# A vision tower on one core: four engines take the stages of four batches in other lists

### Which function is being tuned?

```python
h = tokens(x)                       # 16x16 patches, four shifted projections, ln with gain and bias
h = h + rope_attn_block(ln(h))      # 8 heads, rope, softmax, Wo, ln, relu MLP 128-512-128, ln
h = h + tril_mlp(ln(h))             # two 128x128 lower triangles, gelu between
h = h + diff_attn(ln(h))            # softmax(q1 k1) - lam * softmax(q2 k2), group norm, out_w
# the last block:
x1 = layernorm(h, ln1_g, ln1_b)
p = softmax(einsum('bqhd,bkhd->bhqk', x1 @ wq, x1 @ wk) * dh ** -0.5)
x = h_ln + einsum('bhqk,bkhd->bqhd', p, x1 @ wv) @ wo
x2 = layernorm(x, ln2_g, ln2_b)     # router: 64 experts, top 2, capacity 72
buf = zeros(E, C, H).at[ef, posc].add(tok)
y = einsum('ecf,efh->ech', gelu(einsum('ech,ehf->ecf', buf, w1) + b1), w2) + b2
return h_all + x + combine(y, gates)
```

### What does the change do?

The four lists are replaced. Entries that emitted nothing are gone, and the remaining entries stand in another order. The diff is cut to the stretch about batch 3's last attention and the lists' heads; the rest changes in the same way.

```diff
     "pe": """
-    tok_z:0 tok_shift:0 tok_z:1 tok_shift:1 tok_turn:0 tok_z:2 tok_turn:1 tok_shift:2 tok_norm_a:0 tok_z:3
...
-    dif_scores2:3 dif_flip:2 dif_v:3 dif_pv:2 moe_qk:0 gn_sum:2 gn_center:2 dif_sums2:3 moe_turn:1 gn_var:2
-    moe_scores:0 dif_sums:3 moe_sums:0 moe_qk:1 moe_scores:1 dif_mix:3 gn_apply:2 dif_out:2 dif_flip:3 moe_v:0
-    dif_pv:3 moe_flip:0 moe_norm_a:2 gn_sum:3 moe_sums:1 moe_v:1 moe_pv:0 gn_center:3 moe_norm_b:2 moe_turn:2
-    gn_var:3 moe_qk:2 gn_apply:3 moe_out:0 rt_norm_a:0 moe_scores:2 moe_flip:1 dif_out:3 moe_pv:1 rt_norm_b:0
-    rt_turn:0 moe_out:1 rt_logits:0 moe_sums:2 rt_gate:0 moe_norm_a:3 moe_v:2 moe_flip:2 moe_pv:2 moe_norm_b:3
-    rt_norm_a:1 rt_count:0 rt_norm_b:1 moe_out:2 moe_turn:3 rt_norm_a:2 rt_turn:1 rt_logits:1 moe_qk:3 rt_gate:1
-    moe_scores:3 rt_norm_b:2 moe_sums:3 rt_count:1 rt_turn:2 rt_logits:2 moe_v:3 moe_flip:3 moe_pv:3 moe_out:3
-    rt_gate:2 rt_count:2 rt_norm_a:3 rt_norm_b:3 rt_turn:3 rt_logits:3 rt_gate:3 rt_count:3
+    tok_z:0 tok_shift:0 tok_turn:0 tok_z:1 tok_shift:1 tok_z:2 tok_turn:1 tok_shift:2 tok_z:3 tok_turn:2 src_turn:0
...
+    moe_turn:0 dif_scores2:3 dif_out:1 moe_qk:0 dif_v:3 dif_pv:2 moe_scores:0 moe_v:0 moe_turn:1 gn_sum:2
+    dif_flip:3 gn_var:2 dif_pv:3 moe_qk:1 gn_sum:3 dif_out:2 gn_var:3 moe_v:1 moe_scores:1 dif_out:3 moe_flip:0
+    moe_turn:2 moe_pv:0 moe_out:0 moe_qk:2 moe_flip:1 moe_scores:2 moe_pv:1 moe_turn:3 rt_turn:0 moe_out:1 moe_qk:3
+    rt_logits:0 moe_v:2 moe_scores:3 moe_flip:2 rt_count:0 moe_pv:2 rt_turn:1 moe_out:2 rt_logits:1 moe_v:3
+    rt_count:1 moe_flip:3 rt_turn:2 moe_pv:3 moe_out:3 rt_logits:2 rt_count:2 rt_turn:3 rt_logits:3 rt_count:3
     """,
     "dve": """
...
-    gn_center:2 dif_mix:3 gn_var:2 gn_rstd:2 moe_qk:0 moe_scores:0 dif_flip:3 gn_apply:2 moe_v:0 dif_out:2
-    moe_turn:1 moe_norm_a:2 moe_qk:1 dif_pv:3 moe_scores:1 moe_sums:0 gn_sum:3 moe_sums:1 moe_flip:0 moe_pv:0
-    moe_v:1 moe_norm_b:2 gn_center:3 moe_turn:2 gn_var:3 gn_rstd:3 moe_out:0 moe_flip:1 moe_qk:2 rt_norm_a:0
-    gn_apply:3 moe_scores:2 dif_out:3 rt_norm_b:0 moe_pv:1 moe_norm_a:3 moe_norm_b:3 moe_sums:2 moe_v:2 rt_turn:0
-    moe_flip:2 moe_out:1 rt_logits:0 rt_norm_a:1 rt_gate:0 rt_norm_b:1 moe_turn:3 rt_count:0 moe_qk:3 moe_pv:2
-    rt_turn:1 moe_out:2 rt_logits:1 rt_norm_a:2 rt_gate:1 moe_scores:3 rt_norm_b:2 rt_count:1 moe_sums:3 rt_turn:2
-    rt_logits:2 moe_flip:3 moe_v:3 rt_gate:2 moe_pv:3 moe_out:3 rt_norm_a:3 rt_norm_b:3 rt_turn:3
-    rt_count:2 rt_logits:3 rt_gate:3 rt_count:3
...
+    gn_center:2 gn_var:2 gn_rstd:2 moe_scores:0 gn_sum:3 gn_apply:2 gn_center:3 gn_var:3 dif_out:2 gn_rstd:3
+    moe_norm_a:2 moe_sums:0 gn_apply:3 moe_scores:1 dif_out:3 moe_norm_a:3 moe_sums:1 moe_out:0 rt_norm_a:0
+    moe_scores:2 moe_out:1 rt_norm_a:1 moe_sums:2 rt_logits:0 rt_gate:0 moe_scores:3 rt_count:0 moe_out:2
+    rt_norm_a:2 rt_logits:1 moe_sums:3 rt_gate:1 rt_count:1 moe_out:3 rt_norm_a:3 rt_logits:2 rt_gate:2 rt_count:2
+    rt_logits:3 rt_gate:3 rt_count:3
     """,
```

More of the change, by code:

```diff
@@ L191 @@
-    dif_qk:2 dif_sums:1 gn_var:0 dif_scores:2 gn_apply:0 gn_rstd:2 dif_norm_b:3 dif_scores2:2 dif_mix:1 dif_out:0
-    dif_flip:1 moe_norm_a:0 dif_pv:1 gn_sum:1 dif_sums:2 dif_turn:3 gn_center:1 gn_var:1 moe_norm_b:0 dif_qk:3
-    dif_scores:3 gn_rstd:3 gn_apply:1 dif_v:2 dif_out:1 dif_sums2:2 dif_mix:2 moe_norm_a:1 moe_turn:0 moe_norm_b:1
-    dif_scores2:3 dif_flip:2 dif_v:3 dif_pv:2 moe_qk:0 gn_sum:2 gn_center:2 dif_sums2:3 moe_turn:1 gn_var:2
-    moe_scores:0 dif_sums:3 moe_sums:0 moe_qk:1 moe_scores:1 dif_mix:3 gn_apply:2 dif_out:2 dif_flip:3 moe_v:0
@@ L201 @@
-    rt_gate:2 rt_count:2 rt_norm_a:3 rt_norm_b:3 rt_turn:3 rt_logits:3 rt_gate:3 rt_count:3
+    tok_z:0 tok_shift:0 tok_turn:0 tok_z:1 tok_shift:1 tok_z:2 tok_turn:1 tok_shift:2 tok_z:3 tok_turn:2 src_turn:0
+    rope_qk:0 tok_shift:3 tok_turn:3 src_turn:1 rope_v:0 rope_scores:0 rope_qk:1 src_turn:2 rope_v:1 rope_qk:2
+    rope_flip:0 rope_scores:1 rope_pv:0 rope_out:0 rope_v:2 src_turn:3 rope_scores:2 rope_qk:3 rope_flip:1
+    x1_turn:0 rope_pv:1 rope_out:1 net_in:0 rope_scores:3 net_out:0 rope_flip:2 x1_turn:1 rope_pv:2 net_in:1
@@ new lines @@
+    rope_out:2 rope_v:3 rope_flip:3 net_out:1 rope_pv:3 x1_turn:2 rope_out:3 net_in:2 mix_turn:0 net_out:2 mix_in:0
+    x1_turn:3 mix_out:0 net_in:3 net_out:3 mix_turn:1 mix_in:1 dif_turn:0 mix_out:1 dif_qk:0 dif_scores:0 dif_v:0
+    mix_turn:2 mix_in:2 dif_scores2:0 mix_turn:3 mix_out:2 dif_turn:1 mix_in:3 dif_qk:1 mix_out:3 dif_scores:1
+    dif_flip:0 dif_pv:0 dif_scores2:1 dif_turn:2 gn_sum:0 dif_v:1 dif_qk:2 dif_scores:2 gn_var:0 dif_flip:1
+    dif_scores2:2 dif_out:0 dif_turn:3 dif_pv:1 dif_v:2 gn_sum:1 dif_qk:3 dif_scores:3 gn_var:1 dif_flip:2
@@ L203 @@
     """,
     "act": """
[L205 to L229, removed]
@@ L230 @@
-    rt_turn:3 rt_logits:3 rt_gate:3 rt_count:3
+    tok_z:0 tok_turn:0 tok_z:1 tok_norm_b:0 tok_z:2 tok_turn:1 src_norm_b:0 tok_z:3 tok_norm_b:1 src_turn:0
+    tok_turn:2 tok_norm_b:2 src_norm_b:1 tok_turn:3 rope_qk:0 src_turn:1 rope_v:0 src_norm_b:2 src_turn:2
+    rope_scores:0 tok_norm_b:3 rope_v:1 rope_qk:1 rope_flip:0 rope_pv:0 rope_qk:2 src_norm_b:3 rope_scores:1
+    src_turn:3 rope_v:2 x1_norm_b:0 rope_flip:1 rope_qk:3 rope_pv:1 x1_turn:0 rope_scores:2 net_in:0 x1_norm_b:1
+    rope_flip:2 x1_turn:1 rope_pv:2 rope_scores:3 net_in:1 x2_norm_b:0 rope_v:3 rope_flip:3 x1_norm_b:2 rope_pv:3
@@ new lines @@
+    x1_turn:2 mix_norm_b:0 net_in:2 mix_turn:0 x2_norm_b:1 x1_norm_b:3 mix_in:0 x1_turn:3 net_in:3 mix_norm_b:1
+    x2_norm_b:2 dif_norm_b:0 mix_turn:1 mix_in:1 dif_turn:0 x2_norm_b:3 dif_qk:0 mix_norm_b:2 dif_v:0 mix_turn:2
+    mix_norm_b:3 dif_norm_b:1 mix_in:2 dif_scores:0 mix_turn:3 dif_turn:1 dif_scores2:0 mix_in:3 dif_qk:1
+    dif_flip:0 dif_norm_b:2 dif_pv:0 dif_scores:1 gn_center:0 dif_turn:2 dif_scores2:1 dif_v:1 dif_norm_b:3
+    dif_qk:2 dif_flip:1 gn_apply:0 dif_scores:2 dif_pv:1 dif_scores2:2 dif_turn:3 dif_v:2 gn_center:1 dif_qk:3
@@ new lines @@
+    moe_norm_b:0 dif_flip:2 gn_apply:1 dif_scores:3 moe_turn:0 moe_qk:0 dif_scores2:3 dif_v:3 dif_pv:2 moe_norm_b:1
+    moe_v:0 moe_turn:1 gn_center:2 dif_flip:3 dif_pv:3 gn_apply:2 gn_center:3 moe_qk:1 moe_scores:0 gn_apply:3
+    moe_v:1 moe_norm_b:2 moe_flip:0 moe_scores:1 moe_pv:0 moe_turn:2 moe_norm_b:3 moe_qk:2 moe_flip:1 rt_norm_b:0
+    moe_pv:1 moe_turn:3 moe_scores:2 rt_turn:0 moe_qk:3 rt_logits:0 rt_gate:0 moe_v:2 rt_norm_b:1 moe_flip:2
+    moe_pv:2 rt_turn:1 moe_scores:3 rt_logits:1 rt_gate:1 moe_v:3 rt_norm_b:2 moe_flip:3 rt_turn:2 moe_pv:3
@@ L231 @@
+    rt_logits:2 rt_gate:2 rt_norm_b:3 rt_turn:3 rt_logits:3 rt_gate:3
     """,
     "dve": """
[L233 to L241, removed]
@@ L242 @@
-    x1_turn:3 mix_in:0 mix_norm_a:1 mix_norm_b:1 net_in:3 mix_out:0 x2_norm_a:2 x1_affine:3 dif_norm_a:0 net_out:3
-    x2_norm_a:3 mix_turn:1 mix_in:1 x2_norm_b:2 dif_norm_b:0 x2_norm_b:3 dif_turn:0 mix_out:1 dif_qk:0 mix_norm_a:2
-    dif_scores:0 dif_norm_a:1 mix_norm_b:2 mix_turn:2 mix_norm_a:3 mix_norm_b:3 dif_v:0 dif_norm_b:1 mix_in:2
-    dif_turn:1 dif_scores2:0 dif_sums:0 dif_sums2:0 mix_out:2 mix_turn:3 dif_mix:0 mix_in:3 dif_qk:1 mix_out:3
-    dif_scores:1 dif_flip:0 dif_norm_a:2 dif_pv:0 dif_scores2:1 dif_norm_a:3 dif_norm_b:2 gn_sum:0 dif_sums:1
@@ L247 @@
-    gn_center:0 dif_v:1 dif_sums2:1 gn_var:0 dif_norm_b:3 gn_rstd:0 dif_turn:2 dif_qk:2 dif_mix:1 dif_scores:2
-    gn_apply:0 dif_turn:3 dif_scores2:2 dif_flip:1 dif_out:0 dif_sums:2 dif_qk:3 dif_pv:1 gn_sum:1 moe_norm_a:0
-    gn_center:1 gn_var:1 gn_rstd:1 moe_norm_b:0 dif_sums2:2 dif_mix:2 dif_v:2 dif_flip:2 dif_pv:2 gn_apply:1 dif_v:3
-    dif_scores:3 dif_out:1 moe_norm_a:1 dif_scores2:3 dif_sums:3 moe_norm_b:1 dif_sums2:3 gn_sum:2 moe_turn:0
-    gn_center:2 dif_mix:3 gn_var:2 gn_rstd:2 moe_qk:0 moe_scores:0 dif_flip:3 gn_apply:2 moe_v:0 dif_out:2
@@ L257 @@
-    rt_logits:2 moe_flip:3 moe_v:3 rt_gate:2 moe_pv:3 moe_out:3 rt_norm_a:3 rt_norm_b:3 rt_turn:3
-    rt_count:2 rt_logits:3 rt_gate:3 rt_count:3
+    tok_shift:0 tok_norm_a:0 tok_shift:1 src_norm_a:0 tok_norm_a:1 tok_shift:2 tok_norm_a:2 src_norm_a:1 rope_qk:0
+    tok_shift:3 tok_norm_a:3 src_norm_a:2 rope_scores:0 rope_qk:1 rope_sums:0 rope_qk:2 src_norm_a:3 rope_scores:1
+    rope_out:0 x1_norm_a:0 rope_sums:1 rope_qk:3 rope_scores:2 rope_out:1 x1_norm_a:1 rope_sums:2 net_out:0
+    rope_scores:3 x2_norm_a:0 rope_sums:3 rope_out:2 x1_norm_a:2 x2_norm_b:0 mix_norm_a:0 net_out:1 rope_out:3
@@ new lines @@
+    x2_norm_a:1 x1_norm_a:3 net_out:2 x2_norm_b:1 mix_norm_a:1 mix_out:0 x2_norm_a:2 dif_norm_a:0 net_out:3
+    x2_norm_a:3 x2_norm_b:2 x2_norm_b:3 mix_out:1 mix_norm_a:2 mix_norm_a:3 dif_norm_a:1 dif_scores:0 dif_scores2:0
+    mix_out:2 dif_sums:0 dif_sums2:0 dif_mix:0 mix_out:3 dif_norm_a:2 dif_scores:1 dif_norm_a:3 gn_sum:0
+    dif_scores2:1 gn_center:0 dif_sums:1 dif_sums2:1 gn_var:0 dif_mix:1 gn_rstd:0 dif_scores:2 gn_apply:0
```

(31 more changed lines are left out.)

9 lines of the change are left out of this document (7 added, 2 removed).

### What does the profiler show before the change?

The page is one execution under the profiler, slowest core; times in us unless marked ns, Lnnn a source line. Parts: engine busy times, 40 slices in busy tenths (PEclk is TensorE's granted clock), DMA queues, the critical chain, the costliest instruction groups (busy, mean ns, idle before and its releaser), DMA issues.

```text
span 420.9 us, 10393 instructions
## 1 busy us (share of the span) xinstructions
PE 329.6 (78%) x3936; PEld 283.9 (67%) x3936; DVE 233.6 (56%) x615; ACT 223.2 (53%) x640; POOL 200.1 (48%) x312
## 2 busy tenths in 40 slices
PE   8858767888859558876978666369999899999960
PEld 6646556776546446654767545259999899999950
DVE  1475886744397967887558675453333333333324
ACT  2346657776686645585476743300454555555530
POOL 3177586568640131622214656562255455555550
PEclk9998999999688765596689856557999999999995
...
GB/s 280 374 404 258 116 21 96 2 2 1 2 2 2 2 2 2 0 4 0 3 2 2 11 19 18 6 11 116 205 310 301 282 319 318 321 314 316 142 12 168
DMA packets 21235, 50.14 MB, mean 119 GB/s; under 512 B 4116, under 2 KB 10340, under 8 KB 21058
## 3 DMA queue, kind: packets, MB, share of 16 engines
...
## 4 chain that ended last, share of the span: by engine, by line
PE 56%; DVE 16%; ACT 11%; POOL 6%; issue 5%; DMA 3%; SPq 1%; another core or an unknown queue 0%; POOLq 0%; DVEq 0%
PE bank L762 35%; PE scores L762 17%; ACT work L1063 5%; DVE mx L1292 3%; DVE work L1301 2%; DVE stats L1229 2%; POOL rstd L647 2%; DMA work<-in_patches 2%; ACT norm L1063 2%; PE bank L771 1%; PE bank L837 1%; ACT src L1063 1%; ACT xT L1063 1%; PE bank L1005 1%; DVE sm L1310 1%
## 5 line engine op out<-in xcount | busy, mean ns | idle before, releaser
L1063 ACT ACTIVATE work<-scores,b1T 128x72 f32<-128x72 f32 x256 | 61.2, 322 | 69.9 <-PE scores L762 65.9
L762 PE MATMUL bank<-ring,work 128*72 128x128 f32 x512 | 97.2, 274 | 0.0
L762 PE MATMUL scores<-work,ring 128*128 128x72 f32 x512 | 89.1, 258 | 1.3 <-DVE work L1435 1.1
L754 POOL DMA_INDIRECT expert_rows<-work,put_u x64 | 59.8, 935 | 63.0 <-issue 43.6
L762 PEld LDWEIGHTS scores<-work,ring 128*128 128x128 f32 x512 | 76.9, 191 | 1.7 <-DVE work L1435 1.2
L1063 ACT ACTIVATE work<-bank 128x288 f32<-128x288 f32 (+2 forms) x136 | 47.4, 375 | 52.4 <-PE bank L762 35.0
L1461 DVE TENSOR_SCALAR work<-bank,work 72x128 f32<-72x128 f32 x64 | 22.2, 347 | 70.5 <-issue 46.8
L762 PEld LDWEIGHTS bank<-ring,work 128*72 128x72 f32 x512 | 53.8, 145 | 0.2 <-ACT work L1063 0.2
L645 POOL TENSOR_SCALAR rstd<-mv 96x3 f32<-96x3 f32 x32 | 9.5, 296 | 71.2 <-DVE mv L1232 70.1
L762 PE MATMUL bank<-xTp,wT 128*128 128x288 f32 x80 | 36.6, 614 | 4.5 <-ACT xTp L1063 2.6
L762 PE MATMUL bank<-wT,xTp 128*128 128x128 f32 x192 | 29.4, 317 | 2.7 <-ACT work L1063 2.7
...
## 6 DMA issues: line engine op xcount, KB each, us to landing
...
expert_rows<-work,put_u POOLq DMA_INDIRECT x64
```

What stands on the lines that cost most here:

```text
L754: pool.indirect_dma_start(out=ytok[:, :], out_offset=bass.IndirectOffsetOnAxis(ap=put_u[:, e:e + 1], axis=0), in_=ys[0:CAP, e % NY, :], in ...
L762: return nc.tensor.matmul(o, a, b, start=start, stop=stop)
L1063: return nc.scalar.activation(o, i, f, **kw)
```

### How long did it take before?

| | |
|---|---|
| time, median of 3 | 419.59 us (417.38 to 420.24) |
| span of the profiled execution | 420.9 us |
| PE busy | 329.6 us (78%) |
| DVE busy | 233.6 us (56%) |
| ACT busy | 223.2 us (53%) |
| POOL busy | 200.1 us (48%) |
| mean granted TensorE clock | 0.844 |

### What happened to the run time?

Change in run time: -3.9%.

The kernel after takes 402.3 us (median of 4 runs, 401.59 to 402.63) beside 418.75 us before: ratio 0.961, 95% interval 0.958 to 0.964, so 16.4 us less. The forecast was 412.6 us in a range of 404 to 421.

A forecast was written before the change was run, and what follows sets the result against it. Before the experts no engine is full; each takes its list in order, so the loss is waiting for the batch at hand. 419.6 - 5 (end waits) - 2 (150 to 175 us) = 412.6 us, range 404 to 421.

The forecast's parts named there:

- The experts are fixed: From 291 us on: PE busy 113.8 of 130 us with the same instructions, so this part was taken as unchanged.
- Of the less dense stretch from 150 to 175 us another 2: Before the experts, PE busy 18.3 and DVE 17.6 of 25 us: the new order was to save 2 us.
- Of the waits at the end, 5 us recovered: End before the experts: of DVE's 7.4 us of waits for batch 3's scores and output projection, 5 us saved.
- counter-case: Last chain before the experts: moe_sums:3 waits on DVE behind other entries, 4 us more, 423.6 us; slower by over 1%: 0.15.

### Why was the prediction right in its direction and wrong in its size?

The forecast took 7 us off: 5 of DVE's waits for batch 3 at the end, and 2 for all the rest. The measured difference is 16.4 us (419 to 402).

**The main cause.** Only the order of the four lists changed, and it decides how long engines wait for each other before the experts start. The new order cuts that time with the same work on every engine: the first expert starts at 274.8 us instead of 294.7 in the profiles (the old kernel's profiled execution was about 4 us slower than its median), and the 125 us behind it stay. Most of the gain arises before the end. With the new lists kept up to about 195 us and the old order behind them, the kernel took 407.1 us; with the old order up to there and only the end new, 417.9 us. So the first two thirds carry about 12 of the 16.4 us. With extra matmuls that keep the TensorE clock up, the new order is still worth 13 us, of which about 9 lie in the first two thirds and 4 to 5 in the end. So most of the gain isn't the clock's; that the missing 3 us come through the clock is likely but not shown, since they are hardly more than the intervals.

**"The experts are fixed": right.** From the first expert's transpose to the end it is 126.2 us before and 125.1 us after.

**"Of the less dense stretch from 150 to 175 us another 2": this is the step that failed.** It was the forecast's only term for everything before the end, sized from one window, and it stands against 12 us measured. New up to about 90 us alone gives 1.2% (5.2 us), new from 90 to 195 us alone 1.2% (5.2 us), and by the kernels around it that middle is worth 7 to 9.5 us. I read the lists for the end, where the page shows the emptiest slices, and didn't compare them for the rest.

**"Of the waits at the end, 5 us recovered": the size was near by luck, the mechanism was wrong.** The order of the end is worth 4.1 us behind the new rest and 3.8 to 4.7 us with extra matmuls, but 1.7 us behind the old rest. The forecast took its 5 us from DVE's two waits for batch 3, 2.2 us for its scores and 5.2 us for its output projection. Most of that belonged to the one profiled execution: in the profiles of the thirteen other kernels with the old end, the two waits are 0 to 0.2 and 1.6 to 2.4 us. With the new end the first is nothing and the second 6.1 to 6.6 us, so together they grew. What the new end does is start batch 3's scores far earlier (220.7 us, against 235.8 us with the same new order up to 195 us and the old one behind it) and then take longer over them: 21.5 us from the scores to the output projection instead of 14.8. Pulling batch 3 forward pays only as far as that lengthening and the delay of the other batches leave something over. With the old order up to 195 us, batch 3's scores came 11.1 us earlier but batch 2's router logits 4.0 us later, and the time fell by 0.4% only.

**The counter-case, batch 3's sums behind four stages on DVE, 4 us more: the delay is there, its effect on the time isn't.** From batch 3's scores to its sums it is 5.0 us before (252.7 - 247.8) and 9.4 us after (230.1 - 220.7), so 4.4 us more, as the counter-case had it (in the other kernels with the old end it is 6.4 to 6.9 us, in those with the new one 8.8 to 9.4). DVE does the other batches' work in that stretch, with one wait of 0.5 us. Since the scores came so much earlier, the kernel as a whole still got faster.

**What the clock does with it.** A changed wait can change the clock of the stretch behind it. With one norm moved ahead on ACT, PE waited 3.2 and 2.1 us and was busy 2.9 of the 5 us from 125 to 130 us; from 130 to 140 us it then ran at a granted clock of 0.50 (1.2 GHz). The old kernel waited once, 4.2 us, was busy 5.0 of those 5 us, and had 1.00 (2.4 GHz) behind them. Batch 1's scores came 6.2 us later with the norm moved, yet the time didn't change. The Trainium skill's page "TensorE: Matmul & The Clock Gate", section "What's actually happening", says that the clock follows how busy PE has been; these windows agree. It also says there, of the ramp at a kernel's start, that for modelling it costs under 1% of a typical kernel. This kernel's clock falls and rises again many times, and here 74 matmuls put into the waits made the old kernel 1.3% faster by themselves, so that figure doesn't carry over to it.

**What isn't settled.** Which entries carry the gain of the first two thirds isn't shown, and single moves don't add. In the old kernel PE waited 3.5 us for one reduction on DVE and 3.5 us for one batch's scores to be centred. PE's dif_flip:1 ahead of dif_scores2:2 gave 2.2 us, DVE's gn_sum:0 ahead of dif_scores2:1 2.5 us, ACT's dif_norm_b:1 ahead of dif_scores:0 nothing; the first two together gave nothing, all three together cost 7.8 us. In part the trace shows the way: a 3.50 us wait became 1.08 and one of 2.76 opened two entries later, and at 180 us neither kernel with one of these two moves was ahead of the old one. Why the three together are that bad I can't say. It isn't the clock: with extra matmuls in both kernels they cost 2.2%, without them 1.9%. Nor is the middle's worth alone at a raised clock known.
